# Three matmuls that nobody reads in each half step of a scan, and a split moved from GpSimd to VectorE

## The edit

In phase 2 TensorE issues three extra bf16 matmuls of 384 columns at the end of each half step, into unused columns of the bank that holds the hidden state's sums; nothing reads them. Before the first two half steps' logits there are six more each, and their ends have nine. The first three operations of GpSimd's tile loop, a split of a tile into a high and a low part, become one VectorE operation per tile, a bitwise AND with a mask held in PSUM, done once per step in steps 10 to 41 of the scan; GpSimd waits for it by a semaphore. GpSimd takes its first root and the reciprocal in the correction steps from what ScalarE and VectorE computed in phase 1. The nine operations that prepare `b_out` move from GpSimd's end of phase 2 ahead of the scan. In phase 1 the bias of `fold` is added by VectorE to the PSUM bank in place of two matmuls per group, and the last normalisation comes later in VectorE's order.

```diff
+SPLIT = 10
+        cen_high = R23[:, NT * C:].rearrange("p (j c) -> p j c", j=NT)
...
+        bdiag, brows = (ring[2][1][:, i * C:(i + 1) * C] for i in (2, 3))
...
+        mask = bank[0][:, P:2 * P]
...
+            pool.wait_ge(s_w, 16 * 7)
+            only = [ident[:, k:k + 1].to_broadcast([P, C]) for k in range(3)]
+            own(pool.tensor_copy(bout3[:], ROW["b_out"]))
+            own(ptt(cl, ROW["b_out"], bout3[:], ALU.subtract))
+            own(ptt(pr2, bout3[:], only[0], ALU.mult))
+            own(pool.tensor_copy(bout3[:], cl))
+            own(ptt(er, cl, bout3[:], ALU.subtract))
+            own(ptt(pr, bout3[:], only[1], ALU.mult))
+            own(ptt(pr2, pr2, pr, ALU.add))
+            own(ptt(er, er, only[2], ALU.mult))
+            own(ptt(bout3[:], pr2, er, ALU.add))
             pool.wait_ge(S("scan_begun"), 3)
...
             for j in range(NT):
                 own.do(ptt(cen[:, j], X[:, j], mean[:, j:j + 1].to_broadcast([P, C]), ALU.subtract))
             own.sync()
+            pool.nop().then_inc(S("centred"), 1)
...
-            own(ptt(std, var, half[:], ALU.pow))
+            own(pool.tensor_copy(std, sdx[:]))
             for _ in range(2):
-                own(ptt(inv, std, minus1[:], ALU.pow))
                 split(sh, sl, std)
                 own(ptt(td, std, std, ALU.mult))
                 product_error(sh, sl, sh, sl, td, te, tf)
                 own(ptt(ta, var, td, ALU.subtract))
                 own(ptt(ta, ta, te, ALU.subtract))
-                own(ptt(ta, ta, inv, ALU.mult))
+                own(ptt(ta, ta, rsx[:], ALU.mult))
                 own(ptt(ta, ta, half[:], ALU.mult))
                 own(ptt(std, ta, std, ALU.add))
             own(ptt(rstd, std, minus1[:], ALU.pow))
...
             with pool.Fori(0, NT) as j:
-                own.loop(j, 15)
-                c, q = one(cen, j), one(xhat, j)
+                own.loop(j, 12)
+                c, ch, q = one(cen, j), one(cen_high, j), one(xhat, j)
                 rh_, rl_, rlo_ = (v[:, ds(j, 1)].to_broadcast([P, C]) for v in (rh, rl, rlo))
-                own.apart(ptt(cl, c, splitter[:].to_broadcast([P, C]), ALU.mult))
-                own.apart(ptt(pr, cl, c, ALU.subtract))
-                own.apart(ptt(ch, cl, pr, ALU.subtract))
+                wait_apart(pool, S("high_split"), j + 1)
                 own.apart(ptt(cl, c, ch, ALU.subtract))
                 own.apart(ptt(er, ch, rh_, ALU.mult))
                 own.do(ptt(er, er, q, ALU.subtract))
...
                 own.apart(ptt(c, q, er, ALU.add))
-                own.end(NT, 15)
...
             pool.nop().then_inc(S("quotients_summed"), 1)
 
-            pool.wait_ge(s_w, 16 * 7)
-            own(pool.tensor_copy(bout3[:], ROW["b_out"]))
...
-            own(ptt(bout3[:], pr2, er, ALU.add))
             phase_end(pool, 2)
...
+            def ew_bias(n):
+                dve.wait_ge(S("ew_ready"), n + 1)
+                ps = bank[4 + n % 3][:].rearrange("p (j c) -> p j c", j=TPG)
+                tt(ps, ps, beside(brows), ALU.add).then_inc(S("ew_biased"), 1)
+
             def ew_low(n):
...
-            own(stt(absx, ident[:], b_cs[:], absx, ALU.mult, ALU.add))
+            own.do(stt(absx, ident[:], b_cs[:], absx, ALU.mult, ALU.add))
+            own(tsc(bdiag, ident[:], COL["b_comb"], None, ALU.mult))
...
             stats(3)
-            normalise(3)
             dve.wait_ge(S("pe_prepared"), 1)
             own(tsc(srow, bank[7][:, 0:C], 1e-30, 1e30, ALU.max, ALU.min))
             own(tsc(srow.bitcast(U32), srow.bitcast(U32), EXPONENT, None, ALU.bitwise_and))
             own(tsc(srow, srow, 2.0 ** -14, None, ALU.mult))
             dve.nop().then_inc(S("dve_prepared"), 1)
             own(dve.reciprocal(irow, srow))
-            own.do(tt(W["WcaT"], W["WcaT"], irow, ALU.mult))
-            own(tt(brow, bank[7][0:1, 2 * C:3 * C], irow[0:1], ALU.mult))
-            own(dve.tensor_copy(brow2[:, 0], brow))
-            tt(brow2[:, 1], brow, brow2[:, 0], ALU.subtract).then_inc(S("dve_prepared"), 1)
+            tt(W["WcaT"], W["WcaT"], irow, ALU.mult).then_inc(S("dve_prepared"), 1)
+            own.do(tt(brows, bank[7][:, 2 * C:3 * C], irow, ALU.mult))
+            normalise(3)
             own(tt(W["WcxT"], W["WcxT"], irow, ALU.mult))
...
-            for n in range(3):
-                low_x(n + 3)
-                ew_low(n)
-            low_x(6)
-            low_x(7)
-            for n in range(3, NG):
+            ew_bias(0)
+            for n in range(NG):
+                if n + 3 < NG:
+                    low_x(n + 3)
+                if n + 1 < NG:
+                    ew_bias(n + 1)
                 ew_low(n)
             for n in range(NG):
                 dve.wait_ge(S("xl_ready"), n + 1)
                 tt(XL[0:NB, n * 8:(n + 1) * 8, :], bank[n % 4][0:NB, :].rearrange("b (t l) -> b t l", l=NS),
                    battn[:].unsqueeze(1).to_broadcast([NB, 8, NS]), ALU.add).then_inc(S("xl_taken"), 1)
+            dve.wait_ge(S("xl_taken"), NG)
+            tsc(mask.bitcast(U32), ident[:].bitcast(U32), 0, HIGH12, ALU.bitwise_and, ALU.bitwise_or)                .then_inc(S("mask_made"), 1)
             scan_begin(dve)
...
+                if tile is not None:
+                    tt(one(cen_high, tile).bitcast(U32), one(cen, tile).bitcast(U32), mask.bitcast(U32),
+                       ALU.bitwise_and).then_inc(S("high_split"), 1)
                 if begin:
...
-            with dve.Fori(1, NS) as t:
-                own.loop(t - 1, 4)
-                pair(0, t, 1, t - 1, True, True)
-                pair(1, t, 0, t, True, True)
-                own.end(NS - 1, 4)
+            for first, last, split in ((1, SPLIT, False), (SPLIT, SPLIT + NT, True), (SPLIT + NT, NS, False)):
+                if split:
+                    dve.wait_ge(S("mask_made"), 1)
+                    dve.wait_ge(S("centred"), 1)
+                with dve.Fori(first, last) as t:
+                    own.loop(t - first, 4)
+                    pair(0, t, 1, t - 1, True, True)
+                    pair(1, t, 0, t, True, True, t - SPLIT if split else None)
+                    own.end(last - first, 4)
...
-                act.wait_ge(S("ew_ready"), n + 1)
+                act.wait_ge(S("ew_biased"), n + 1)
...
-                for k in range(2):
-                    mm(bank[4 + n % 3][:], ones1[:], brow2[:, k:k + 1].to_broadcast([1, TPG, C]), start=(k == 0),
-                       stop=False, skip_group_check=True)
                 for q in range(TPG):
                     j = n * TPG + q
                     last = mm(bank[4 + n % 3][:, q * C:(q + 1) * C], ctxT[:, j * P:(j + 1) * P], W["WcaT"],
-                              start=False, stop=True, skip_group_check=True)
+                              start=True, stop=True)
                 last.then_inc(S("ew_ready"), 1)
...
-            pe.transpose(bank[7][0:1, 2 * C:3 * C], COL["b_comb"], ident[:])
+            mm(bank[7][:, 2 * C:3 * C], onesM, bdiag, start=True, stop=True)
...
+            AWAKE = 3
+            spare = [bank[6 + g][:, P:4 * P] for g in range(2)]
+
+            def keep_awake(ps, n, start):
+
+                rhs = WP["WhhT"][:].rearrange("p i c -> p (i c)")[:, 0:ps.shape[1]]
+                for _ in range(n):
+                    mm(ps, WP["WhhT"][:, 0], rhs, start=start, stop=start, skip_group_check=True)
...
+                if begin and not end:
+                    keep_awake(spare[a], 6, True)
                 if begin:
                     mm(psL[a], ident[:, a * BG:(a + 1) * BG], one(XL, ta_), start=True, stop=False)
...
                     for i in range(2):
                         mm(psC[a], WP["WcxT"][:, i], x_t, start=(i == 0), stop=False, skip_group_check=True)
+                    keep_awake(spare[a], AWAKE if end else 3 * AWAKE, False)
             scan(pe, pair)
```

More of the change, by code:

```diff
@@ L192, in program @@
         sdx, rsx = sb("sdx", [P, NT]), sb("rsx", [P, NT])
-        ctxmax, scol, b_cs, splitter = (sb(n, [P, 1]) for n in ("ctxmax", "scol", "b_cs", "splitter"))
+        ctxmax, scol, b_cs = (sb(n, [P, 1]) for n in ("ctxmax", "scol", "b_cs"))
         h = [sb(f"h{g}", [P, BG]) for g in range(2)]
@@ L200, in program @@
         comb16 = [sb(f"comb16{g}", [P, 2, BG], F16) for g in range(2)]
-        brow2 = sb("brow2", [1, 2, C], F16)
-        ones1 = sb("ones1", [1, P], F16)
         comb = [sb(f"comb{g}", [P, BG]) for g in range(2)]
@@ L211, in program @@
         cl, er, pr, pr2 = (ring[0][i // 2][:, i % 2 * C:(i % 2 + 1) * C] for i in range(4))
-        ch = ring[1][0][:, 0:C]
         absw, mB, srow, irow = (ring[2][0][:, i * C:(i + 1) * C] for i in range(4))
         onesM, absx = (ring[2][1][:, i * C:(i + 1) * C] for i in range(2))
-        brow = ring[2][1][0:1, 2 * C:3 * C]
+        bdiag, brows = (ring[2][1][:, i * C:(i + 1) * C] for i in (2, 3))
         gw1, gwq, gwv, wq_rows = (a16[:].rearrange("p j i -> p (j i)")[:, i * C:(i + 1) * C] for i in range(4))
@@ L1296, in _ @@
```

(12 more changed lines are left out.)

## The program it belongs to

```python
def step(carry, x):                       # per sequence; x is the layer-normalised input of one step
    h, stopped = carry
    stop = jnp.logical_or(stopped, jnp.mean(x) == 0)
    logits = jnp.concatenate([x, h]) @ W_attn.T + b_attn
    aw = jax.nn.softmax(logits)
    applied = aw @ enc                    # 64 context rows
    comb = jax.nn.relu(jnp.concatenate([x, applied]) @ W_comb.T + b_comb)
    h_new = jnp.tanh(comb @ W_ih.T + b_ih + h @ W_hh.T + b_hh)
    out = h_new @ W_out.T + b_out
    out = jnp.where(stop, jnp.zeros_like(out), out)
    h = jnp.where(stop, h, h_new)
    return ((h, stop), out)
...
x = x + _L0_xcond_ref(_layernorm(x, axis=-1), cond_1024, ctx_1024, ...)
x = x + _L0_ffn_ref(...)
x = x + _L1_xcond_ref(...)
x = x + _L1_ffn_ref(...)
```

## Baseline

| What | before |
|---|---|
| median of three runs | 1220.85 us |
| profiled execution | 1220.83 us, span 1219.1 us |
| TensorE busy, share of the span | 976.5 us, 80% |
| GpSimd busy | 554.0 us, 45% |
| scan begins / its last ScalarE operation starts | 68.94 us / 432.95 us |
| one half step in the steady scan (start to start) | 2.83 us |
| TensorE busy in 76 to 432 us | 334.45 of 356 us |
| granted TensorE clock, 62 to 72 us / 76 to 432 us | 1.00 / 0.50 |
| GpSimd's tile loop begins / its channel sums begin | 165.90 us / 437.03 us |
| GpSimd's last operation of phase 2 starts | 471.39 us |

### One profiled run, no edit

The page is one execution under the profiler, slowest core; times in us unless marked ns, Lnnn a source line. Parts: engine busy times, 40 slices in busy tenths (PEclk is TensorE's granted clock), DMA queues, the critical chain, the costliest instruction groups (busy, mean ns, idle before and its releaser), DMA issues.

```text
span 1219.1 us, 33650 instructions
## 1 busy us (share of the span) xinstructions
PE 976.5 (80%) x10748; PEld 767.8 (63%) x10748; DVE 765.0 (63%) x3138; ACT 587.7 (48%) x1766; POOL 554.0 (45%) x1099
## 2 busy tenths in 40 slices
PE   2989999999999913867772766657678999999998
PEld 1677777777777713743561544445466888888887
DVE  7555555555555502478779999989965555555555
ACT  5534444444444402525666878888772222222222
POOL 2079877777777764302238485674880000000000
PEclk9965555555555555559896887878758999999999
DMA  4000000000000001010400000000000000000000
GB/s 181 1 1 0 0 0 0 0 0 0 0 0 0 0 1 52 0 70 2 173 1 1 2 1 1 1 1 2 1 0 1 9 9 9 0 9 9 9 9 9
DMA packets 3880, 17.16 MB, mean 14 GB/s; under 512 B 1009, under 2 KB 1137, under 8 KB 3057
## 3 DMA queue, kind: packets, MB, share of 16 engines
q1 hardware_dynamic: 3824, 16.52, 3.5%
HBM read 14.42 MB, written 2.10 MB: 14 GB/s over the span
## 4 chain that ended last, share of the span: by engine, by line
PE 29%; DVE 14%; POOL 6%; ACT 3%; issue 3%; ACTq 0%; DVEq 0%; POOLq 0%; PEldq 0%
PE bank L1205 15%; PE bank L1198 9%; DVE bn L447 2%; DVE R L728 2%; POOL rs L460 1%; POOL rs L503 1%; DVE mv L451 1%; POOL ring L512 1%; DVE ring L716 1%; PE bank L1156 1%; DVE ring L601 1%; POOL ve L459 1%; PE bank L1169 1%; POOL nm L458 1%; PE bank L1125 1%
## 5 line engine op out<-in xcount | busy, mean ns | idle before, releaser
L971 ACT ACTIVATE ring<-bank 128x512 f32<-128x512 f32 x128 | 76.6, 598 | 218.4 <-PE bank L1205 212.0
L1205 PE MATMUL bank<-zT_high_,weights_halves 128*128 x512 | 166.2, 406 | 6.5 <-DVEq L314 3.3
L1680 PEld LDWEIGHTS bank<-awb,W1B 128*128 128x128 f16 x4096 | 119.0, 104 | 22.3 <-issue 21.5
L790 DVE TENSOR_TENSOR ring<-ring,bank 128x512 f32<-128x512 f32 x128 | 88.1, 688 | 70.9 <-PE bank L1205 57.3
L1680 PE MATMUL bank<-awb,W1B 128*128 128x4 f16 x4096 | 129.6, 167 | 0.4 <-DVE awb L1538 0.4
L1198 PEld LDWEIGHTS bank<-W1B,ring 128*128 128x128 f32 x1024 | 123.0, 192 | 4.7
L1198 PE MATMUL bank<-W1B,ring 128*128 128x128 f32 x1024 | 123.3, 275 | 0.0
L778 DVE SCALAR_TENSOR_TENSOR X<-bank,R,X 128x128 f32 x256 | 72.1, 344 | 64.0 <-PE bank L1198 64.0
L1205 PEld LDWEIGHTS bank<-zT_high_,weights_halves 128*128 128x128 f32 x512 | 93.1, 191 | 24.7 <-issue 7.2
L1205 PE MATMUL bank<-zT_low,weights_halves 128*128 x256 | 102.1, 399 | 0.0
L1616 ACT ACTIVATE h<-bank,b_h 128x32 f32<-128x32 f32 x128 | 36.7, 287 | 111.1 <-PE bank L1698 111.1
(11 more groups left out here) (380 smaller groups left out, 2397.6 us busy)
## 6 DMA issues: line engine op xcount, KB each, us to landing
X<-x_dram SPq DMA_DIRECT2D x4, 512.0 KB, 5.8
R<-ctxT_dram SPq DMA_DIRECT2D x1, 2048.0 KB, 12.4
R<-ctx_tok_dram SPq DMA_DIRECT2D x1, 2048.0 KB, 7.6
R<-condb_dram SPq DMA_DIRECT2D x1, 2048.0 KB, 7.8
W1B<-wgu_dram SPq DMA_DIRECT2D x1, 2048.0 KB, 12.3
out_dram<-X SPq DMA_DIRECT2D x8, 256.0 KB, 2.0
W1B<-wgf_dram SPq DMA_DIRECT2D x1, 1024.0 KB, 4.8
W1B<-wdn_dram SPq DMA_DIRECT2D x1, 1024.0 KB, 14.9
```

Of the source, the lines that this page charges most:

```text
L790: tt(ring[2 + f][e % 2][:], ring[f][e % 2][:], bank[2 + f][:], ALU.mult).then_inc(S("prod"), 1)
L971: act.activation(ring[f][e % 2][:], bank[f][:], ACT.Silu).then_inc(S("ffn_silu"), 1)
L1205: last = mm(ps, wgu2[w_][:, e, at:at + P], zT2[z_][:, ds(n * 512, 512)], start=(i == 0), stop=(i == 2))
L1680: last = mm(psC[g][:, 4 * p:4 * p + 4], EWp[i][:, g * (BG // 2) + p, :], awb[g][:, 2 * p:2 * p + 2, :].rearrange("p b k -> p (b k)"), star ...
```

## Measured

New time over old: 1.0416, so slower.

The changed kernel takes 1272.75 us, the median of four runs (1268.05 to 1273.32), against 1220.76 us before: 1.0416 times as long, 95% interval 1.0391 to 1.0442. The forecast was 1153 us in a range of 1138 to 1190, so it is off by 120 us and on the wrong side. The mechanism named as the strongest way to the other side is the one that happened.

A forecast was written before the change was run, and what follows sets the result against it. GpSimd bounded phase 2 before, the scan after: phase 2 would end at about 402 us for 472, 70 us less, later phases hardly changed, giving 1151 us; likeliest put at 1153, range 1138 to 1190.

The forecast's parts named there:

- the strongest way to the other side: Phase 2 scan: clock stays 0.50, half steps grow to about 3.8 us, kernel takes about 1300 us; chance of slower 0.13.
- GpSimd set the end of the phase before, and would be done near 398 us, before the scan: Phase 2: GpSimd, ending at 471.84 us before, loses 51, 16 and 3 us; the scan becomes the bound.
- Phase 1 shorter by about 4 us: Phase 1: folds paced by TensorE lose two 512-column matmuls each, so it is about 4 us shorter.
- The forecast end of the scan: Phase 2: begun 4 us earlier and lasting 328 us for 362, the scan ends near 397 us, level with GpSimd.
- 1,152 extra columns a half step would raise the clock to 1.00 and hold it: Phase 2 scan: the added matmuls' columns bring TensorE's granted clock from 0.50 to 1.00 and hold it.
- At full clock the half step would be 2.56 us, with room for about 0.5 us of added matmuls: Phase 2 scan: chain loses about 0.27 us from 2.83; attention's small matmuls, some 0.3 us shorter, help make the room.
- The work moved to VectorE: Phase 2: GpSimd's loop loses 1.76 us a tile, less some 0.15 us for the new wait; no VectorE cost counted.

## Afterwards

### Why the prediction was wrong

**The main cause.** The three added matmuls run at half clock. In the changed kernel they occupy TensorE's queue for 1.08 us in each half step, while only 0.34 us of it was free there (1.08 less 0.74); so each of about 128 half steps grows by 0.74 us, from 2.83 to 3.57, and these steps are the path that ends the phase. With these matmuls left out and all else of the change kept, the kernel took 1173.96 us for 1272.75; put alone on the kernel before, they made 1280.9 us (one run) of 1220.5. They do not bring what they would have to: the granted clock fell to 0.50 near 72 us, 10 us into the scan, and stayed there to its end.

**GpSimd set the end of the phase before, and would be done near 398 us, before the scan: right, with luck in the number.** Its last operation starts at 398.32 us. But some 6 us of that are waits for VectorE's AND, which the slowed scan brings only every 7.14 us to a loop that could turn in 6.85, and phase 1 got shorter by more than was forecast. Without the added matmuls GpSimd is done at 392.9 us and the scan ends at 426 us, so the scan bounds the phase, as was said.

**Phase 1 shorter by about 4 us: right in its direction, too small.** The scan's first matmul starts at 61.31 us without the added matmuls, for 68.94: 7.6 us. The eight folds took from 34.99 to 52.22 us in the changed kernel, 17.2 us, for 24.0 us before (34.87 to 58.82), 0.84 us less for each, most of the 0.96 us that the two removed matmuls held in it. The forecast end of the scan does not follow from its own terms either: 433 less 4 less 34 (362 to 328 us) is 395 us and not 397, which changes nothing in the outcome.

**1,152 extra columns a half step would raise the clock to 1.00 and hold it: this is the step that failed**, and it decides the sign. The scan of the changed kernel began at full clock, and the clock fell 10 us later, with TensorE busy for 9.85 of the 10 us from 62 to 72; with the added matmuls alone on the kernel before it fell after 16 us, behind three undisturbed half steps of 2.71 us with three matmuls in each. With six for three the clock fell only when TensorE stood idle for 4.26 us, rose again from 0.50 to 1.00 near 95 us and stayed up, and the kernel took 1234.71 us (one run). So the mechanism exists, and its size was assumed without a row that bore it out: nothing in the profile of before showed what load would hold the clock. The profile's "busy 90%" was no help, as TensorE counted 94% busy (334.45 of 356 us) at half clock before the change. The Trainium skill, page "TensorE: Matmul & The Clock Gate", section "What's actually happening", says that the throttled state is the default and that activity releases it. The traces agree in that: more activity, six for three, moved the clock from 0.50 to 1.00.

**At full clock the half step would be 2.56 us, with room for about 0.5 us of added matmuls: the chain was right, the room too large, and what three matmuls need at full clock was not worked out.** With three matmuls of 128 columns for those of 384, one regular half step ran at full clock without being held up by them, and it took 2.55 us; 0.42 us were free in it. Three of 384 columns hold the queue for 0.58 us at full clock, 0.16 more, and half steps with them took 2.71 to 2.72 us. The same sum fits six: 2.55 and 1.07 less 0.42 is 3.20, as measured. The attention's 32 small matmuls, which were to make the room, shrink from 0.88 to 0.82 us and not by 0.3. So even had the clock held, the scan would have gained 0.12 us a half step on its 2.83, 128 x 0.12 = 15 us, and not 34. That comes to 1174 less 15, an estimate of 1159 us: most of the forecast gain was GpSimd's shorter tail and the shorter phase 1, and these matmuls could have added little to it.

**The way to the other side, some 0.35 us a matmul at half clock with 0.1 us free, half steps of 3.8 us, about 1300 us: right in kind.** The matmuls take 0.36 us each (1.08 / 3). The free gap was 0.34 us and not 0.1: it was read from the modelled end of the last real matmul, 0.27 us after its start, while an added matmul can start 0.08 us after that start (in the changed kernel the last real pair starts at 237.51 us and the first added one at 237.59 us). Half steps of 3.57 us and not 3.8, and so 1272.75 us and not 1300, follow from that. Chance 0.13 was too little for a branch whose only alternative rested on an assumption about the clock.

**The work moved to VectorE: neutral, as assumed.** Without the added matmuls, the AND of 0.29 us falls into VectorE's wait for the logits, of which 0.37 us are left behind it, and half steps with and without it take 2.83 us. In the slowed scan GpSimd waits for it before 26 of its 32 turns, without them before two; both times that is off the path.

### What to carry to other kernels

Filler that keeps a clock up is paid at the low clock until the clock rises, on whatever path it stands in, and it has to be enough to hold the clock or it is pure cost; read the granted clock of the stretch before believing in it. Work out first what the full clock could return: here the chain is made of short operations on three engines. Full clock with three of 384 columns gave 2.71 us a half step against 2.83 us at half clock without, and full clock with filler that fits into the free time gave 2.55 us, which over the whole scan would be worth 128 x 0.28 = 36 us (an estimate); but such filler did not hold the clock in the one run that had it (three of 128 columns), and the six that held it cost more than they brought (3.20 us). And measure the parts of a bundle apart: 46.6 us of gain, by shortening GpSimd's tail and phase 1, were hidden under 98.8 us of loss.

### What the runs showed of the hardware that was not expected

One VectorE operation took 4 us and ended with a run of GpSimd's. In the changed kernel's timeline:

```profile
75.94 11.51 POOL L1341 TENSOR_TENSOR R<-X,tok 128x128 f32<-128x128 f32 x32
...
83.56 3.94 DVE L1550 TENSOR_TENSOR h<-h 128x32 f16<-128x32 f32 x1
...
87.56 0.31 PE L1728 MATMUL bank<-h,WhhT_parts 128*128 128x32 f16 x5 [3.23 <-DVE h L1550]
```

GpSimd runs 32 operations with no wait between them, to 87.45 us. The third of VectorE's subtractions L1550 in that stretch, under 0.5 us elsewhere in that stretch, ends only as that run ends, at 87.50 us, and TensorE waits 3.23 us for it. The same happened with six of the added matmuls for three (4.92 us, ending at 86.92 us, GpSimd's run at 86.87) and with the three put alone on the kernel before (5.67 us, ending at 94.68, GpSimd's run at 94.64), and not in the kernel before, without the added matmuls, or with those of 128 columns, all with the same 32 operations. That GpSimd is what holds it is read from these ends, 0.04 to 0.05 us apart three times; no run took GpSimd's operations away. Which one of VectorE's operations is caught seems to hang on how the two engines' starts fall; that was not tried. The Trainium skill, page "SBUF — State Buffer", section "Who interferes with whom", says that VectorE and GpSimd share one port pair under an exclusive lock. The traces agree with a block of VectorE by GpSimd, and show it to outlast several GpSimd operations of 0.36 us each (11.51 / 32).

The other surprise is that twice the useless work was 38 us faster (1234.71 us for 1272.75, the first in one run), and that at full clock the attention's matmuls of four columns, each with its own load of weights, took 0.82 us for 0.88: the clock hardly matters for them.
